# Combining the second expert choice in layer 0: a ScalarE scale and a VectorE sum in place of one fused VectorE operation

### What is the reference?

```python
logits = xf @ Wr.T + br
routing = jax.nn.softmax(logits, axis=-1)
sel_w, sel_idx = jax.lax.top_k(routing, 2)
sel_w = sel_w / jnp.sum(sel_w, axis=-1, keepdims=True)
h = jax.nn.gelu(einsum('nd,edf->enf', xf, W1) + b1)
y = einsum('enf,efd->end', h, W2) + b2
out = einsum('ne,end->nd', combine, y)      # combine holds sel_w
...
t = t + out                                  # then layer 1: norm, pooling mix, experts
```

### What does the change do?

Combine of images 0 and 1 after layer 0 now does what the last unit did: ScalarE multiplies the second choice's rows by their shares in place (`scaled`, four pieces of eight 128x128 blocks for each image), and VectorE waits for the piece and adds it in sums of 128x512. The first choice stays as it was. The ScalarE steps stand in WHEN one tile ahead of the step that turns the same quarter back to channels; two of those turning steps move by 0.4 of a tile. Image 0 of layer 1 (unit 2's own outputs, combined beside unit 3) keeps the old form.

```diff
     steps = [(read, "outputs", b, 0, 1, 2, 3)]
-    steps += [(state[q], "mix_state", b, q) for q in range(QUARTERS)]
+    for q in range(QUARTERS):
+        steps += [(state[q], "scaled", b, q), (state[q] + 1, "mix_state", b, q)]
...
-    mixing(0, read=3, state=(6, 7, 7.6, 8), norm=11, route=(28.6, 29.3), slots=32, rows=(31, 32.6, 33, 34),
+    mixing(0, read=3, state=(5, 5.6, 6, 7), norm=11, route=(28.6, 29.3), slots=32, rows=(31, 32.6, 33, 34),
            invert=(35.6, 36.6, 37, 38)),
-    mixing(1, read=0, state=(2, 2.6, 3, 4), norm=5, route=(23.6, 24.3), slots=26.6, rows=(26, 27, 27.6, 28),
+    mixing(1, read=0, state=(1, 1.6, 2, 2.6), norm=5, route=(23.6, 24.3), slots=26.6, rows=(26, 27, 27.6, 28),
...
+        def products(u, q):
+
+            return {0: 0, 1: QUARTERS, UNITS - 1: 2 * QUARTERS}[u] + q + 1
...
-            def last_products():
-
-                u = UNITS - 1
-                for q in range(pieces(u)):
+            def scaled(u, *parts):
+
+                for q in parts:
                     act.wait_ge(s_y_in[u][q], 16 * CHOICES)
                     for t in range(BLOCKS)[piece(u, q)]:
                         ins = act.activation(work_tok[CHOICES][:, t, :], work_tok[CHOICES][:, t, :], ACT.Copy,
...
-                        if k == CHOICES - 1 and u == UNITS - 1:
-
-                            dve.wait_ge(s_shared, q + 1)
-                            ap = tok[b][:, piece(u, q), :]
-                            groups.step(dve.tensor_tensor(ap, ap, work_tok[1 + k][:, piece(u, q), :], ALU.add))
+                        if k == CHOICES - 1 and u != IMAGES:
+
+                            dve.wait_ge(s_shared, products(u, q))
+                            part = piece(u, q)
+                            for t in range(part.start, part.stop, GROUP):
+                                ap = tok[b][:, t:t + GROUP, :]
+                                groups.step(dve.tensor_tensor(ap, ap, work_tok[1 + k][:, t:t + GROUP, :], ALU.add))
                             continue
```

More of the change, by code:

```diff
@@ L646, in tiles @@
                 tile_steps(u, step, plan(u, route_turn=route_turn, route_exp=route_exp, mix_state=mix_state, mix_norm=mix_norm,
-                                              route_rows=route_rows, mix_score=mix_score))
+                                              route_rows=route_rows, mix_score=mix_score, scaled=scaled))
             for b in range(IMAGES):
@@ L672, in _ @@
                 tiles(u)
-            last_products()
+            scaled(UNITS - 1, *range(pieces(UNITS - 1)))
             assert turned.n == BANKS
```

### What did one profiled run look like?

One profiled execution on the slowest core, in us unless ns is written; L12 is line 12 of the kernel. 1 busy time (PEld: TensorE's weight loads), 2 busy tenths in 40 slices (PEclk: granted clock), 3 DMA queues, 4 the chain that ended last, 5 costly groups with the idle time before them and its releaser, 6 DMA issues.

```text
span 1065.2 us, 14830 instructions
## 1 busy us (share of the span) xinstructions
PE 776.3 (73%) x4324; PEld 677.8 (64%) x4324; DVE 584.7 (55%) x1315; ACT 539.7 (51%) x1455; POOL 649.3 (61%) x600
## 2 busy tenths in 40 slices
PE   5304339998987989876977399766988878878770
PEld 4203238987877867665876287655878867767670
DVE  6997781364310088999666698999484004100005
ACT  6501407474555556544466076444395655555543
POOL 1250036777777687888743736888557777777730
PEclk8555559999998999989888689999789998998975
DMA  4000134444477684534355654444247766656626
GB/s 171 1 0 1 79 132 125 146 142 145 153 224 212 206 301 129 161 121 125 100 147 173 223 169 134 141 122 123 74 166 211 239 215 212 198 182 208 200 83 236
DMA packets 54527, 163.30 MB, mean 153 GB/s; under 512 B 13792, under 2 KB 13813, under 8 KB 53936
## 3 DMA queue, kind: packets, MB, share of 16 engines
q1 hardware_dynamic: 36016, 126.65, 35.7%
q0 software_dynamic: 18432, 35.70, 12.1%
HBM read 132.93 MB, written 31.46 MB: 154 GB/s over the span
## 4 chain that ended last, share of the span: by engine, by line
PE 38%; POOL 17%; issue 16%; DMA 14%; DVE 8%; ACT 6%; SPq 1%; POOLq 0%; DVEq 0%; ACTq 0%
PE h_ps L757 14%; PE yT_ps L770 12%; POOL xg L495 9%; DMA xg<-xn_rows,tile_rows 8%; POOL y_rows L504 7%; DMA expert<-in_experts 4%; PE acc_ps L709 3%; PE turn_ps L692 3%; PE acc_ps L729 2%; PE xT_ps L746 2%; DMA work<-y_rows 1%; ACT yT L581 1%; DVE tok L1212 1%; ACT work L608 1%; DVE stats L945 1%
## 5 line engine op out<-in xcount | busy, mean ns | idle before, releaser
L504 POOL DMA_INDIRECT y_rows<-yr,tile_rows x288 | 313.9, 1090 | 176.5 <-ACT yr L590 101.6
L495 POOL DMA_INDIRECT xg<-xn_rows,tile_rows x288 | 309.7, 1075 | 173.8 <-DVEq L1178 82.6
L757 PE MATMUL h_ps<-xT,expert 128*128 128x256 f32 (+1 forms) x1408 | 316.4, 379 | 44.9 <-DMA expert<-in_experts 31.9
L570 ACT ACTIVATE hT<-h_ps,expert 128x256 f32<-128x256 f32 (+1 forms) x704 | 254.5, 439 | 117.7 <-PE h_ps L757 117.5
L757 PEld LDWEIGHTS h_ps<-xT,expert 128*128 128x128 f32 x1408 | 252.9, 218 | 72.4 <-issue 44.1
L770 PE MATMUL yT_ps<-hT,expert 128*128 128x256 f32 (+1 forms) x1408 | 289.2, 355 | 0.5 <-ACT yT L581 0.5
L770 PEld LDWEIGHTS yT_ps<-hT,expert 128*128 128x128 f32 x1408 | 244.7, 204 | 26.3 <-ACT yT L581 0.7
L1212 DVE SCALAR_TENSOR_TENSOR tok<-work,share,tok 128x128 f32<-128x128 f32 x224 | 61.3, 346 | 291.5 <-DMA work<-y_rows 291.0
L746 PE MATMUL xT_ps<-ident,xg 128*128 128x128 f32 x288 | 62.5, 301 | 113.3 <-DMA xg<-xn_rows,tile_rows 108.8
L581 ACT ACTIVATE yT<-yT_ps,expert 128x256 f32<-128x256 f32 (+1 forms) x176 | 73.3, 437 | 133.7 <-PE yT_ps L770 133.7
L558 ACT ACTIVATE xT<-xT_ps 128x256 f32<-128x256 f32 x144 | 55.5, 385 | 145.7 <-PE xT_ps L746 145.5
(11 more groups left out here) (197 smaller groups left out, 668.3 us busy)
## 6 DMA issues: line engine op xcount, KB each, us to landing
expert<-in_experts SPq DMA_DIRECT2D x176, 514.5 KB, 3.8
work<-y_rows SPq DMA_DIRECT2D x24, 512.0 KB, 8.1
xn_rows<-work SPq DMA_DIRECT2D x16, 512.0 KB, 3.0
xg<-xn_rows,tile_rows POOLq DMA_INDIRECT x288
y_rows<-yr,tile_rows POOLq DMA_INDIRECT x288
state<-in_x SPq DMA_DIRECT2D x4, 1024.0 KB, 8.1
work<-y_rows SPq DMA_DIRECT2D x16, 256.0 KB, 6.0
out<-tok SPq DMA_DIRECT2D x4, 512.0 KB, 6.5
```

Of the source, the lines that this page charges most:

```text
L495: pool.indirect_dma_start(xg[:, s, h, :], None, xn_rows[unit], bass.IndirectOffsetOnAxis(ap=tile_rows[unit % 2][:, at, 0, h:h + 1], axis=0)) \
L504: pool.indirect_dma_start(y_rows[unit], bass.IndirectOffsetOnAxis(ap=tile_rows[unit % 2][:, at, 1, h:h + 1], axis=0), yr[:, s, h, :], None ...
L570: ins = act.activation(hT[:, s, c, cols], h_ps[c // 2][:, c % 2, cols], func, bias=expert[:, t.load(h) % W_RING, BIAS + c:BIAS + c + 1])
L757: mm = pe.matmul(h_ps[c // 2][:, c % 2, cols], expert[:, t.load(h) % W_RING, c * P:(c + 1) * P], xT[:, t.slot(2), cols], start=True, stop= ...
```

### What were the times without the change?

| what | value |
| --- | --- |
| time, median of 3 (range) | 1066.4 us (1064.14 to 1069.05) |
| the profiled execution: its time, its span | 1066.89 us, 1065.2 us |
| TensorE busy, matmuls | 776.3 us, 73% |
| GpSimd busy | 649.3 us, 61% |
| VectorE busy | 584.7 us, 55% |
| ScalarE busy | 539.7 us, 51% |
| granted TensorE clock, mean | 0.856 |
| chain that ended last | PE 38%, POOL 17%, issue 16%, DMA 14%, DVE 8%, ACT 6% |

### What was predicted before the run?

Around both combines it took GpSimd's unbroken transfers close behind ScalarE's row copies as the bound, with VectorE's combine beside that path. The sum was 1066.4 + 14 (image 1) + 4 (image 0) = 1084 us, range 1074 to 1091 us.

### Faster or slower?

Slower: a run takes 1.4% more time than it did.

The changed kernel is slower. Its median is 1077.8 us (10 runs, 1071.8 to 1085.6) against 1065.9 us for the kernel before in the same sessions (10 runs, 1056.4 to 1070.6). The ratio is 1.0142 with a 95% interval of 1.0100 to 1.0185, about 15 us (11 to 20 us); the two medians differ by 11.9 us. The ratios in this document are taken over fast runs alone, while the medians beside them count every run (in the experiments two of the ten runs with image 1's scalings moved forward were slow, at 1073.8 us, and one of the eight with unread scalings, at 1082.8 us). The profiled execution took 1073.4 us, its span is 1071.7 us.

What follows compares the result with a forecast made beforehand.

Steps and rivals of the forecast that it cites:

- a delay reaches the end nearly whole: Around both combines: GpSimd follows close behind ScalarE's row copies, then issues without a break, so ScalarE or TensorE delays pass through.
- both waits: Image 1: GpSimd's first scatter comes some 8 us later; TensorE, turning normalised tokens ahead of tile 5, stands until 655.
- the first scatter some 8 us later: Image 1: with four scaling batches of 2.6 us between ordinary evictions, GpSimd's first scatter, already 9.4 us late, slips further.
- let TensorE stand until the normalising ends, at 655: Image 1: normalising ends at 655 instead of 637.4; TensorE waits in order ahead of tile 5 until then.
- The term for image 1: Combine ends at 636, 18 later; the reduction after the turning moves from 643.2 to about 657: 14 us.
- The term for image 0: Combine already within its tiles; 10.5 us of scaling partly hidden in ScalarE's gaps, 4 us taken as lost.
- That the saving buys nothing: VectorE saves about 4 us an image, worth nothing by itself: mix's end lies a little ahead of the routing needing it.
- 8 were forecast: VectorE loses 32 fused operations at 0.27 us and gains 8 sums at 0.6 us, saving about 4 us an image.

### Why was the prediction right?

The change takes the multiplication by the second share away from VectorE in the combines of both images after layer 0 and gives it to ScalarE. The time rose by 1.42% (1.00 to 1.85%), about 15 us. Forecast were 1084 us, 18 more than before, with a range of 1074 to 1091; the median came to 1077.8 us. The direction and its mechanism were right. Most sizes were somewhat too large, and one step, that a delay reaches the end nearly whole, did not hold for image 0. So the time lies near the lower end of the range.

**The main cause is image 1, and in it the place of the scalings.** At the boundary between the layers ScalarE idled for 13 us before its first eviction and for 8 us more before the first activation, and VectorE combined image 1 beside this idle time (600.8 to 618.2 us). The change put ScalarE's scalings behind the first activation of layer 1's first tile, at 618.7 to 634.2 us. So the combine ended at 635.6 us, 17.4 later, and the stretch from layer 1's first gather to the reduction of the normalised tokens (the "gap" reduction) grew from 48.0 to 60.1 us. With the same 32 scalings moved ahead of tile 0's step, and nothing else changed, the stretch fell back to 48.0 us and the kernel to 0.9993 of the time before (0.9951 to 1.0036). That excludes the work itself as the cause, and the turning steps that moved with the change, which stayed moved in that run. The Trainium skill, "PSUM — Partial Sum Buffer", section "Engine vs sequencer instructions", calls the queues of ScalarE, VectorE and GpSimd strict FIFO; the trace agrees, since VectorE stood 17.15 us at its first sum while the first choice of the next quarter, which it then added without a wait, stood behind that sum.

**The 12.1 us are two waits that were separated on the chip.** ScalarE's four batches of 2.5 us stand ahead of its first copy of output rows, and GpSimd waits 14.8 instead of 9.4 us to scatter them. With scalings whose result nobody reads, this wait stayed and the stretch grew by 4.6 us. TensorE turns the normalised tokens in order ahead of tile 5 and has to wait for the late VectorE: with VectorE's waits kept and 28 of 32 scalings left out, the first scatter was on time and the stretch grew by 7.3 us. The sum is 11.9 us. The forecast had both waits, but put the first scatter some 8 us later, where the rows show 5.5 us from the first gather (38.8 against 33.3); this did not enter its sum. It also let TensorE stand until the normalising ends, at 655; TensorE began at 647.8, after a wait of 4.76 us, and followed VectorE's pace to that end.

**That the delay would reach the end was right for image 1 in the main.** The step was that GpSimd follows close behind ScalarE and then issues without a break, so that a delay passes through. The 13.4 us at the gap reduction (the lateness against the trace before, 1.2 us of it from earlier) were 13.4 us at every scatter of tiles 4 to 20 beside which image 1 is mixed. At tile 22 the lateness was 9.5 us: GpSimd had waited 7.97 us there before the change, behind the routing steps, and now waited 5.00. In the last unit it was 11.5 us. What moved it between these two was not tried. The rows so account for 10 to 12 us of the loss; the ten runs put it at 15 us, with an interval from 11 to 20 us, and where the rest would be is not known.

**The term for image 1, 14 us, was nearly right:** 12.1 us measured in the stretch, the reduction at 656.5 us where 657 was forecast, the combine's end at 635.6 where 636 was. The two clock times agree so closely partly by luck, since the changed kernel was 1.2 us late before this stretch began.

**The term for image 0 failed.** 4 us were put down as lost for its 10.5 us of scaling. With the new form in image 0 alone the kernel took 0.9979 of the time before (0.9947 to 1.0012), at most 1.3 us more. The size was not far off where the delay arose: in that run GpSimd's scatters were 4.4 us late ahead of the combine and 9.2 us late from tile 10 to tile 26, 4.8 us more; in the changed kernel the same difference was 1.9 us. What failed is that it would last. The lateness fell to 5.2 us by layer 1's first gather, and in the changed kernel to 1.2 us. VectorE had stood 7.87 us in the routing of image 0 for ScalarE's copies and 8.01 us for a product of TensorE; with the new form in image 0 alone these waits were 6.27 and 6.23 us. The lateness was taken up by waits that were there anyway; that it is these two alone is not shown.

**That the saving buys nothing came true, but its reason was not tested.** VectorE's busy time fell by 7.2 us (584.7 to 577.5), where 8 were forecast. The reason given was that the end of mix lies ahead of the routing that needs it. But in no run of the new form did a combine end earlier than before by more than 0.1 us, counted from the first gather or scatter of its tiles. With image 1's scalings moved ahead, VectorE waited 3.70 us for the first of them and ended the combine 22.9 us after the first gather, where it had been 23.0 us. What an earlier end of the combine would be worth stays open.

### What carries over to other kernels?

When work moves from one engine to another, look first at the hour at which the old engine did it and at where the new engine's program stands in that hour. Work that was done in an idle stretch turns into delay when it is put behind the next stage's first steps, and an in-order consumer then adds a second wait to the first; here, with the same work placed in the new engine's own idle time, no loss could be measured. A delay found beside the change is also not yet a loss: follow it to the next stretch in which the engines wait anyway. To split such a loss, keep the work and drop the dependence in one run, and keep the dependence and drop the work in another.

### What did the runs show of the hardware?

A scaling of 128x128 float32 on ScalarE has a mean duration of 405 ns in the changed kernel, but 32 in a row take 9.44 us, 295 ns each (in the run with all of image 1's scalings together): a batch is shorter than count times mean. The Trainium skill, "VectorE: DVE Perf Modes", section "The TRN2 errata", has 224 cycles plus one per element at 1.2 GHz for ScalarE from SBUF to SBUF, an estimate of 293 ns for 128 elements, which agrees with the row's pace and not with its mean duration. The same holds for VectorE's fused operation, 346 ns on the mean and 17.46 us for 64 in a row in the kernel before, 273 ns each.
